# VectorE's product with C reads its rows from SBUF instead of a copy in PSUM

## The diff under test

VectorE's product with C takes the row from `c_bc` in SBUF, and waits for the DMA that brought it instead of for ScalarE's copy. ScalarE's `copy_c` and its calls are gone. The place in the ring of C becomes free when VectorE's product is done, where it was free after the copy. The bank that held the copy (5) joins the banks of TensorE's jobs, which now take turns over three instead of two. GpSimd's products are as they were.

```diff
-STEP_BANKS = banks_of(EVERY_JOB, (6, 7))
-PROLOGUE_BANKS = banks_of(PROLOGUE, (6, 7))
-EPILOGUE_BANKS = banks_of(EPILOGUE, (6, 7, 2, 3))
+STEP_BANKS = banks_of(EVERY_JOB, (5, 6, 7))
+PROLOGUE_BANKS = banks_of(PROLOGUE, (5, 6, 7))
+EPILOGUE_BANKS = banks_of(EPILOGUE, (5, 6, 7, 2, 3))
...
-        y_ps, da_ps, c_ps = ps[0:2], ps[2:5], ps[5]
+        y_ps, da_ps = ps[0:2], ps[2:5]
...
                     if n == 0 or old in ODD_ON_DVE:
-                        sp.wait_ge(c_copied, snap(sp, WEIGHED * b0 + weighed_at(old, n) + 1))
+                        sp.wait_ge(weighed, WEIGHED * b0 + weighed_at(old, n) + 1)
...
-            def copy_c(b, k, n, first):
-
-                at = weighed_at(k, n)
-                act.wait_ge(c_loaded[n][k % RING_BC], 16 * (STEPS // RING_BC * b + k // RING_BC + 1))
-                if not (first and at == 0):
-                    act.wait_ge(weighed, WEIGHED * b + at)
-                act.activation(c_ps[:], c_bc[:, k % RING_BC, n], ACT.Copy).then_inc(c_copied, 1)
...
-                    if (k - 1) % STEPS in ODD_ON_DVE and not (first and k == 0):
-                        copy_c(b, k, 0, first)
...
-                    if k in ODD_ON_DVE:
-                        copy_c(b, k, 1, first)
-                    else:
-                        copy_c(b, k + 1, 0, first)
...
             def weigh(b, k, n):
 
-                at = WEIGHED * b + weighed_at(k, n)
-                dve.wait_ge(c_copied, at + 1)
+                dve.wait_ge(c_loaded[n][k % RING_BC], 16 * (STEPS // RING_BC * b + k // RING_BC + 1))
                 dve.wait_ge(scanned, SCANS * b + PER_STEP * k + GW * (n + 1))
                 h = v[:, k % RING_V, :, n]
-                dve.tensor_tensor(h, h, c_ps[:].unsqueeze(1).to_broadcast([P, GW, L]), ALU.mult).then_inc(weighed, 1)
+                dve.tensor_tensor(h, h, c_bc[:, k % RING_BC, n].unsqueeze(1).to_broadcast([P, GW, L]), ALU.mult).then_inc(weighed, 1)
```

More of the change, by code:

```diff
@@ L259, in mamba @@
         da_made, dbu_made, scanned = sem("da_made"), sem("dbu_made"), sem("scanned")
-        c_copied, weighed, odd_weighed = sem("c_copied"), sem("weighed"), sem("odd_weighed")
+        weighed, odd_weighed = sem("weighed"), sem("odd_weighed")
         skipped, turned, y_taken = sem("skipped"), sem("turned"), sem("y_taken")
@@ L699, in _ @@
                 decay(0, s, True)
-            copy_c(0, 0, 0, True)
             def body(b, past, last):
```

## What the kernel has to compute

```python
deltaA = jnp.exp(jnp.einsum('bld,dn->bldn', delta, A))
deltaBu = jnp.einsum('bld,bln,bld->bldn', delta, B, u)
def step(h, inputs):
    dA_t, dBu_t, C_t = inputs
    h = h * dA_t + dBu_t
    y = jnp.einsum('bdn,bn->bd', h, C_t)
    return (h, y)
...
y = y + u * D
y = y * jax.nn.silu(res)
out = y @ W_out + x
```

## Baseline

| | |
|---|---|
| time, median of 3 runs | 2984.97 us (2978.29 to 2987.96) |
| profiled execution, its own time | 2986.94 us |
| its span | 2985.2 us |
| mean granted TensorE clock | 0.911 of full speed |
| busy, PE | 2409.1 us (81%) |
| busy, DVE (VectorE) | 2023.4 us (68%) |
| busy, ACT (ScalarE) | 1725.5 us (58%) |
| busy, POOL (GpSimd) | 1990.2 us (67%) |
| copies of C to PSUM, ACT | 352, 211.3 us |
| products with C, DVE | 352, 420.5 us |
| products with C, POOL | 160, 378.7 us |
| products with B, POOL | 256, 1160.6 us |

### Its profile

The page is one execution under the profiler, slowest core; times in us unless marked ns, Lnnn a source line. Parts: engine busy times, 40 slices in busy tenths (PEclk is TensorE's granted clock), DMA queues, the critical chain, the costliest instruction groups (busy, mean ns, idle before and its releaser), DMA issues. The chain is left out here.

```text
span 2985.2 us, 31042 instructions
## 1 busy us (share of the span) xinstructions
PE 2409.1 (81%) x9769; PEld 1441.7 (48%) x9769; DVE 2023.4 (68%) x2349; ACT 1725.5 (58%) x2702; POOL 1990.2 (67%) x750
## 2 busy tenths in 40 slices
PE   7678777987887798788779878886867999999940
PEld 2344544554454455445445544554545665566520
DVE  2688988988888799889879888898853111111137
ACT  4767786787778678777867777777510112211212
POOL 0988997998889799889979887999700111111136
PEclk9789899999999999999999999998868999999975
DMA  3444554445455445545454455545345111221148
GB/s 120 158 159 147 177 174 152 160 162 181 150 178 162 157 153 183 174 147 186 160 165 156 164 175 163 169 159 179 128 160 234 67 64 64 68 67 64 64 134 295
DMA packets 188606, 446.48 MB, mean 150 GB/s; under 512 B 21784, under 2 KB 21912, under 8 KB 187160
## 3 DMA queue, kind: packets, MB, share of 16 engines
q1 hardware_dynamic: 158208, 373.70, 37.8%
q0 software_dynamic: 10800, 35.40, 3.8%
q10 hardware_dynamic: 19440, 35.40, 3.1%
HBM read 400.00 MB, written 44.42 MB: 149 GB/s over the span
## 5 line engine op out<-in xcount | busy, mean ns | idle before, releaser
L957 DVE TENSOR_TENSOR_SCAN v<-ps,v 128x512 f32<-128x512 f32 x1024 | 1198.1, 1206 | 128.6 <-ACT ps L662 125.3
L462 POOL TENSOR_TENSOR v<-du,b_bc 128x2048 f32<-128x2048 f32 x256 | 1160.6, 4542 | 123.0 <-PE ps L842 108.5
L662 ACT ACTIVATE ps<-delta,a_neg 128x512 f32<-128x512 f32 x1024 | 693.1, 691 | 361.9 <-DVE v L957 359.8
L795 PE MATMUL ps<-xn_t,w_in 128*128 128x512 f32 x1024 | 524.4, 661 | 180.6 <-DVE u L917 116.3
L842 PEld LDWEIGHTS ps<-ident,v 128*128 128x128 f32 x4096 | 489.9, 146 | 205.0 <-issue 136.2
L842 PE MATMUL ps<-ident,v 128*128 128x128 f32 x4096 | 541.0, 282 | 52.6 <-POOL v L470 44.8
L470 POOL TENSOR_TENSOR v<-v,c_bc 128x1024 f32<-128x1024 f32 x160 | 378.7, 2367 | 106.7 <-DVE v L957 106.7
L1205 POOL DMA_INDIRECT xg<-x_dram,got x71 | 67.3, 948 | 567.3 <-PE moe_ps L1285 476.7
L965 DVE TENSOR_TENSOR v<-v,ps 128x1024 f32<-128x1024 f32 x352 | 420.5, 1194 | 20.1 <-ACT ps L670 20.0
L795 PEld LDWEIGHTS ps<-xn_t,w_in 128*128 128x128 f32 x1024 | 207.4, 213 | 427.2 <-issue 232.5
L1294 PE MATMUL moe_ps<-w,xt 128*128 (+1 forms) x1200 | 373.3, 465 | 1.8 <-ACT xt L1383 1.5
(11 more groups left out here) (175 smaller groups left out, 2483.2 us busy)
## 6 DMA issues: line engine op xcount, KB each, us to landing
b_bc<-bc_rows_dram SPq DMA_DIRECT2D x256, 512.0 KB, 4.5
c_bc<-bc_rows_dram SPq DMA_DIRECT2D x512, 256.0 KB, 3.7
w_in<-w_in_dram SPq DMA_DIRECT2D x128, 256.0 KB, 2.9
y_rows_dram<-y ACTq DMA_DIRECT2D x71, 256.0 KB, 2.0
w<-w_dram SPq DMA_DIRECT2D x9, 1408.0 KB, 12.9
w_f<-w_f_dram SPq DMA_DIRECT2D x42, 256.0 KB, 6.1
x_in<-x_dram SPq DMA_DIRECT2D x8, 1024.0 KB, 7.5
acc<-x_dram SPq DMA_DIRECT2D x8, 1024.0 KB, 8.0
```

The lines of the kernel that those rows point to most:

```text
L462: pool.tensor_tensor(v[:, k % RING_V], du[:, GW * g:GW * (g + 1)].unsqueeze(2).to_broadcast(each), b_bc[:, k % RING_BC].unsqueeze(1).to_br ...
L662: act.activation(da_ps[s % RING_DA][:], delta[:, blk], ACT.Exp, scale=a_neg[:, blk, state:state + 1]).then_inc(da_made, 1)
L795: last = pe.matmul(bank[:], w_in[:, n % W_RING, c], xn_t[:, c, :], start=c == 0, stop=c == KC - 1)
L957: dve.tensor_tensor_scan(h, da_ps[s % RING_DA][:], h, 0.0, ALU.mult, ALU.add).then_inc(scanned, 1)
```

## Measured

New time over old: 1.129, so slower.

The changed kernel took 3367.01 us (3360.99 to 3373.24), the kernel before 2983.61 us in the same comparison: ratio 1.129, 95% interval 1.1267 to 1.1312. It is 383 us slower.

A forecast was written before the change was run, and what follows sets the result against it. Three engines share the loop with little air; VectorE, waiting on GpSimd, was to set about 9.6 us per step, up from 8.0: 410 us more, less some 25 from the copies, giving 3370 us, between 3190 and 3550.

The forecast's parts named there:

- the conflict: In the loop, VectorE's product with both inputs in SBUF and GpSimd's products exclude each other: 1.6 us per step, 410 us.
- the third bank: Extra PSUM bank for TensorE's jobs: with the copies gone and quicker decays, perhaps 60 us in all.
- The length of a step: Each of 256 loop steps goes from 8.0 us to about 9.6, 1.6 us more.
- The wait of VectorE per product: VectorE meets GpSimd busy about 0.88 of the time, waits half an instruction: 1.7 us on average, 2.3 per step.
- GpSimd's price: GpSimd, kept off 1.2 us for each of 1.38 products per step, needs 8.7 us per step, 180 us more over 256.
- What the copies' removal gave back: VectorE waited 3.7 us per 320 for ScalarE's copies: 24 us over 256 steps, some 25 given back.

## Review

### Why the prediction was right: the product can't run beside GpSimd's

**The main cause.** The changed kernel is 383 us slower because, once both inputs of VectorE's product with C lie in SBUF, it and a product of GpSimd shut each other out: whichever starts second stands still until the other's instruction ends. This is the mechanism that was forecast. With all else equal (two banks, no copies of C's rows), reading the second input from SBUF took 3420.63 us and from PSUM 2959.4 us, with the product at 2762 and 1194 ns. In the trace of the changed kernel 271 of the 281 products that begin while a GpSimd instruction runs end 1.08 to 1.16 us behind its end, however much of it was left; the other 10 began within 0.02 us of it. The Trainium skill, page "SBUF — State Buffer", section "Who interferes with whom", says that a VectorE instruction with two SBUF inputs contends with a GpSimd one that reads SBUF, through a shared read interface, and calls this contention an exclusive lock; the trace agrees, with these 1.08 to 1.16 us.

**It is a wait for the end of an instruction, not shared bandwidth.** With GpSimd's product of 128x2048 cut into two halves, the same work, VectorE's product fell from 2686 to 1900 ns and the time from 3367 to 3247 us.

**The sum.** In runs that change one thing after the other, the copies gone gave 26 us back (2985.5 to 2959.4), the second input in SBUF cost 461 us (to 3420.6), and the third bank gave 54 us back (to 3367). The prediction had 410 us for the conflict, 25 given back by the copies and nothing for the third bank, and came to 3370 where 3367.01 was measured. That these lie 3 us apart is luck: the conflict was sized 51 us too low, the 54 us that the third bank gives back were left out, and the two errors cancel.

**The length of a step** was forecast to go from 8.0 to 9.6 us, 1.6 more. Over the whole loop of 256 steps it went from 8.32 us (2129 / 256) to 9.82 us (2515 / 256), 1.51 more; the 8.0 had come from one stretch of 320 us. Two misses offset each other in it: VectorE's busy time was to rise by about 2.4 us a step and rose by 2.0 (1811.67 to 2327.45 us), and its idle time was to fall to 0.3 us a step and fell only to 0.7 (187.55 us).

**The wait of VectorE per product** was forecast as 1.7 us, with GpSimd busy 0.88 of the time and half an instruction left on average. The product's mean rose by 1.49 us (2686 - 1195), 12% less. Only 281 of 352 products, 0.80, met a running instruction.

**GpSimd's price** was over-sized. It was taken to be kept off for 1.2 us by each of VectorE's products, 352 x 1.2 = 422 us. Its busy time rose by 194.5 us (1990.2 to 2184.7), 0.55 us per product of VectorE: mostly GpSimd is the one that is already running, and VectorE the one that waits. This step carried no weight, as VectorE's side was the longer.

**What the copies' removal gave back** was forecast as about 25 us, from 3.7 us of VectorE's waits for them in 320 us of the trace; with the copies gone and PSUM still read, the kernel was 26 us faster. The 211.3 us of ScalarE's work that went away are not the measure: ScalarE merely waited longer for the scan (before its decays 361.9 us with the copies, 586.8 us with them gone and PSUM still read).

**The third bank** was the term that was missing: the prediction put it into a sum of about 60 us with the copies and left it out of the total. Taken away from the changed kernel it was worth 54 us, and expecting nothing of it because VectorE was full was wrong as well. What it is worth in a kernel that reads PSUM was not measured.

**A rival that fell.** The trace after shows 259.5 us in which GpSimd waits for the load of B, where it was 14.4 before. The load of B stands in SyncE's queue behind a load of C that now waits for the product instead of the copy. It looks like a second cause and isn't: freeing C's places late in the kernel before brought 152.9 us of such waits and a ratio of 0.9995 (0.9985 to 1.0004), and issuing B first in the changed kernel left under 20 us of them and the time at 3375.48 us.

### What to carry to other kernels

Before moving an operand of VectorE from PSUM to SBUF, look at whether GpSimd runs products from SBUF at that time: here a copy of 600 ns on ScalarE, which had slack, kept off 1.49 us of standing still per product. The profile counted this standing still as busy time, so it shows as an instruction that became longer for the same shape, not as idle time; compare the means. If the conflict can't be avoided, cutting the longer instruction on the other engine can win part back (here 120 of 383 us), and test a new wait on a queue for slack before calling it a cause.

### What the runs showed that was not expected

- The order of the starts decides within 0.02 us. VectorE's products that began at most 0.02 us behind a GpSimd instruction, 10 of them, ran in 1.19 us and GpSimd's was held: one of 128x2048 took up to 5.60 us instead of 4.54. All 271 that began later inside one ended 1.08 to 1.16 us behind it.
- A bank more for TensorE's output was worth 54 us in the changed kernel, in which VectorE was busy 94% of a stretch of 320 us, although TensorE was far from full there (243.13 of 320 us).
